# Two-step inverse roots in three layer norms, and one load of expert results per block

**Trace summary.** One profiled execution on the slowest core, in us unless ns is written; L12 is line 12 of the kernel. 1 busy time (PEld: TensorE's weight loads), 2 busy tenths in 40 slices (PEclk: granted clock), 3 DMA queues, 4 the chain that ended last, 5 costly groups with the idle time before them and its releaser, 6 DMA issues.

```text
span 816.2 us, 12603 instructions
## 1 busy us (share of the span) xinstructions
PE 668.8 (82%) x3155; PEld 495.6 (61%) x3155; DVE 626.8 (77%) x1807; ACT 547.6 (67%) x1555; POOL 513.2 (63%) x469
## 2 busy tenths in 40 slices
PE   2123697999999999999699999897778889888991
PEld 1002474877878778778487777775545555556660
DVE  3798987889999999999979888956788785522532
ACT  4513454677988888887467777758777766666771
POOL 2954789798796987969754333542321556776651
PEclk9999999999999999999899999998899999999996
DMA  6600575756667557565366645214112322226425
GB/s 204 231 0 2 151 200 118 185 146 151 162 140 171 142 133 161 144 146 150 86 174 147 164 139 131 70 54 177 58 35 65 101 61 66 77 82 188 123 75 170
DMA packets 100310, 101.55 MB, mean 124 GB/s; under 512 B 8848, under 2 KB 76592, under 8 KB 100112
## 3 DMA queue, kind: packets, MB, share of 16 engines
q1 hardware_dynamic: 94160, 87.18, 41.5%
q0 software_dynamic: 6080, 13.58, 5.2%
HBM read 66.82 MB, written 33.90 MB: 123 GB/s over the span
## 4 chain that ended last, share of the span: by engine, by line
PE 31%; POOL 22%; DVE 22%; issue 11%; ACT 10%; DMA 2%; SPq 2%; DVEq 0%; POOLq 0%; ACTq 0%
POOL av_l L1921 10%; POOL zl_l L1927 5%; PE bank L624 4%; PE bank L625 4%; PE bank L631 4%; POOL planes L1980 3%; ACT terms L1729 3%; PE bank L551 3%; DVE osum_l L1042 2%; PE bank L865 2%; DVE z_l L1155 2%; PE bank L683 2%; POOL wqkvlo_l L1913 1%; PE bank L685 1%; PE bank L684 1%
## 5 line engine op out<-in xcount | busy, mean ns | idle before, releaser
L1927 POOL TENSOR_TENSOR zl_l<-z_l,zh_l 128x512 fp32r<-128x512 f32 x128 | 164.7, 1290 | 101.9 <-ACT zh_l L1679 101.5
L1729 ACT ACTIVATE terms<-bank,w_out_l 128x128 f32<-128x128 f32 x512 | 164.2, 503 | 47.5 <-PE bank L685 46.1
L1921 POOL TENSOR_TENSOR av_l<-sc_l,kd_l 128x512 f32<-128x512 f32 x124 | 149.5, 1232 | 22.8 <-ACT sc_l L1622 18.8
L624 PE MATMUL bank<-zh_l,wqkvhi_l 128*128 128x512 f32 x384 | 156.6, 408 | 6.3 <-ACT zh_l L1679 4.7
L625 PE MATMUL bank<-zh_l,wqkvlo_l 128*128 128x512 f32 x384 | 153.7, 400 | 0.0
L631 PE MATMUL bank<-zl_l,wqkvhi_l 128*128 128x512 f32 x384 | 115.4, 409 | 9.5 <-POOL zl_l L1927 9.2
L1980 POOL DMA_INDIRECT planes<-res_l,dest_l x78 | 76.5, 981 | 64.9 <-issue 31.3
L1679 ACT ACTIVATE zh_l<-z_l 128x512 fp32r<-128x512 f32 x128 | 85.1, 665 | 32.8 <-DVE z_l L1155 23.0
L1155 DVE TENSOR_TENSOR z_l<-bank,w_all_l 128x512 f32<-128x512 f32 x128 | 86.9, 680 | 6.3 <-POOL zl_l L1927 4.2
L1042 DVE TENSOR_REDUCE osum_l<-av_l 128x32 f32<-128x512 f32 x128 | 82.5, 677 | 11.8 <-POOL av_l L1921 11.6
L631 PEld LDWEIGHTS bank<-zl_l,wqkvhi_l 128*128 128x128 f32 x384 | 71.3, 192 | 32.7 <-POOL zl_l L1927 16.6
(11 more groups left out here) (283 smaller groups left out, 1472.7 us busy)
## 6 DMA issues: line engine op xcount, KB each, us to landing
w_all_l<-w_rows SPq DMA_DIRECT2D x128, 256.0 KB, 3.6
sorted<-zero_row SPq DMA_DIRECT2D x30, 585.0 KB, 7.4
xs_l<-sorted SPq DMA_DIRECT2D x78, 65.0 KB
pw_rows<-pw_row_l SPq DMA_DIRECT2D x32, 128.0 KB, 2.6
pw_l<-pw_rows SPq DMA_DIRECT2D x8, 512.0 KB, 4.0
parts_l<-planes SPq DMA_DIRECT2D x16, 256.0 KB, 5.3
w_ff_l<-in_w_ff SPq DMA_DIRECT2D x8, 384.0 KB, 5.9
xT_l<-in_xT SPq DMA_DIRECT2D x8, 256.0 KB, 4.0
```

Source lines behind the costliest of these rows:

```text
L624: e.matmul(bank[i], wqkv[0][:, k, i, :], zh[n % RING], start=k == 0, stop=False)
L1729: e.activation(terms[four // 2][:, :, n % 8], ob[:, col(i)], ACT.Copy, bias=0.0, scale=w_out[b % 2][:, j, n:n + 1]).then_inc(*out_act.up(b ...
L1921: e.tensor_tensor(dst, p, v, ALU.mult).then_inc(*av_made.up(av_count(b, n)[0], "av"))
L1927: e.tensor_tensor(zl[n % RING], z[n % 3], zh[n % RING].bitcast(F32), ALU.subtract).then_inc(*z_split.up(n, "z"))
```

**Starting point.**

| | us |
|---|---|
| median of 3 executions | 818.35 (817.64 to 820.2) |
| the profiled execution | 818.24 |
| its span, first to last instruction | 816.2 |

**Computes.**

```
def _ln(x, g, b):
    m = jnp.mean(x, axis=-1, keepdims=True)
    v = jnp.mean((x - m) ** 2, axis=-1, keepdims=True)
    return (x - m) * jax.lax.rsqrt(v + EPS) * g + b

h = _ln(x, pw_g[pathway_ids], pw_b[pathway_ids])      # norm 1, its tables
h = _ln(h, cp_g[compartment_ids], cp_b[compartment_ids])   # norm 2
...
h = jax.nn.silu(cat @ W1 + b1) @ W2 + b2              # then a norm of h: norm 3
...
y = sum over the token's 2 experts of weight * (silu(gate(t)) * up(t)) @ down
x = x + y
```

**Modification.** Two parts that have nothing to do with each other.

- `norm`: the three Newton steps (9 instructions) become one three-term step (4 instructions: y*y, times v, a polynomial factor, times y) and one Newton step (3 instructions). The constant factor 0.375 of the first is folded into the second's constants. 10 instructions with the shift become 8.
- The results: `planes` keeps a token's two results in neighbouring rows, and a partition's four tokens of a block next to each other, so that block b's results are 4 KB in one piece for each partition. `load_parts` is one transfer of 512 KB; the buffer `parts` has the tile ahead of the plane, and `add_result` reads every second piece of 512 bytes. Only the row numbers in `p2` change for the scatter.

```
@@ norm
-            for k in range(3):
-                e.scalar_tensor_tensor(out=a, in0=y, scalar=-0.5, in1=y, op0=ALU.mult, op1=ALU.mult).then_inc(
-                    *s.up(b, f"{pre}a{k}"))
...
-                e.tensor_tensor(a, a, v, ALU.mult).then_inc(*s.up(b, f"{pre}b{k}"))
...
-                e.scalar_tensor_tensor(out=y, in0=a, scalar=1.5, in1=y, op0=ALU.add, op1=ALU.mult).then_inc(
-                    *s.up(b, f"{pre}y{k}"))
...
+            e.tensor_tensor(a, y, y, ALU.mult).then_inc(*s.up(b, f"{pre}a0"))
...
+            e.tensor_tensor(a, a, v, ALU.mult).then_inc(*s.up(b, f"{pre}b0"))
...
+            e.scalar_tensor_tensor(out=a, in0=a, scalar=-10 / 3, in1=a, op0=ALU.add, op1=ALU.mult).then_inc(
+                *s.up(b, f"{pre}p0"))
...
+            e.scalar_tensor_tensor(out=y, in0=a, scalar=5.0, in1=y, op0=ALU.add, op1=ALU.mult).then_inc(
+                *s.up(b, f"{pre}y0"))
...
+            e.scalar_tensor_tensor(out=a, in0=y, scalar=-0.5 * 0.375 ** 3, in1=y, op0=ALU.mult, op1=ALU.mult).then_inc(
+                *s.up(b, f"{pre}a1"))
...
+            e.tensor_tensor(a, a, v, ALU.mult).then_inc(*s.up(b, f"{pre}b1"))
...
+            e.scalar_tensor_tensor(out=y, in0=a, scalar=1.5 * 0.375, in1=y, op0=ALU.add, op1=ALU.mult).then_inc(
+                *s.up(b, f"{pre}y1"))
@@ add_result (parts is now [P, TILES, 2, P])
-            w.wait_ge(parts_loaded[b % GROUP], 32 * (b // GROUP + 1))
+            w.wait_ge(parts_loaded[b % GROUP], 16 * (b // GROUP + 1))
-                e.tensor_tensor(x1[:, rows, :], x1[:, rows, :], parts[b % GROUP][:, i, :, :], ALU.add).then_inc(
+                e.tensor_tensor(x1[:, rows, :], x1[:, rows, :], parts[b % GROUP][:, :, i, :], ALU.add).then_inc(
@@ load_parts
-            for k in range(2):
-                first = PAD_ROWS + k * NTOK + b * BLK
-                e.dma_start(parts[b % GROUP][:, k, :, :], planes[first:first + BLK, :].rearrange(
-                    "(t p) d -> p t d", t=TILES)).then_inc(parts_loaded[b % GROUP], 16)
+            first = PAD_ROWS + 2 * b * BLK
+            e.dma_start(parts[b % GROUP].rearrange("p t k d -> p (t k d)"), planes[first:first + 2 * BLK, :].rearrange(
+                "(p n) d -> p (n d)", p=P)).then_inc(parts_loaded[b % GROUP], 16)
@@ layout
-    token, tile = np.arange(NTOK).reshape(NBLK * TILES, P).T, np.arange(MTILES)
+    place, tile = 2 * np.arange(NTOK).reshape(NBLK, P, TILES).transpose(1, 0, 2).reshape(P, -1), np.arange(MTILES)
-         PAD_ROWS + np.stack([token, token + NTOK], 2).reshape(P, -1),
+         PAD_ROWS + np.stack([place, place + 1], 2).reshape(P, -1),
```

More of the change, by code:

```diff
@@ L122 @@
 NORM = ["bn0", "bn1", "bn2", "bn3", "ag0", "ag1", "ag2", "ag3", "eps", "seed",
-        "a0", "b0", "y0", "a1", "b1", "y1", "a2", "b2", "y2", "shift"]
+        "a0", "b0", "p0", "y0", "a1", "b1", "y1", "shift"]
 OUT_STEPS = [step for j in range(TILES) for step in (f"half{j}", f"whole{j}")]
@@ L344, in build @@
     pw_row = [at(J, 0, "pw_row0", [P, 2 * P]), at(O, 0, "pw_row1", [P, 2 * P])]
-    parts = several(GROUP, O, 1, "parts", [P, 2, TILES, P])
+    parts = several(GROUP, O, 1, "parts", [P, TILES, 2, P])
     zero_row = whole("zero_row", [P, ROW])
@@ L1287, in norm @@
             w.wait_ge(*s.at(b, f"{pre}seed"))
-            for k in range(3):
-                e.scalar_tensor_tensor(out=a, in0=y, scalar=-0.5, in1=y, op0=ALU.mult, op1=ALU.mult).then_inc(
-                    *s.up(b, f"{pre}a{k}"))
-                yield True
-                w.wait_ge(*s.at(b, f"{pre}a{k}"))
-                e.tensor_tensor(a, a, v, ALU.mult).then_inc(*s.up(b, f"{pre}b{k}"))
-                yield True
-                w.wait_ge(*s.at(b, f"{pre}b{k}"))
-                e.scalar_tensor_tensor(out=y, in0=a, scalar=1.5, in1=y, op0=ALU.add, op1=ALU.mult).then_inc(
-                    *s.up(b, f"{pre}y{k}"))
-                yield True
-                w.wait_ge(*s.at(b, f"{pre}y{k}"))
+            e.tensor_tensor(a, y, y, ALU.mult).then_inc(*s.up(b, f"{pre}a0"))
+            yield True
+            w.wait_ge(*s.at(b, f"{pre}a0"))
+            e.tensor_tensor(a, a, v, ALU.mult).then_inc(*s.up(b, f"{pre}b0"))
+            yield True
+            w.wait_ge(*s.at(b, f"{pre}b0"))
+            e.scalar_tensor_tensor(out=a, in0=a, scalar=-10 / 3, in1=a, op0=ALU.add, op1=ALU.mult).then_inc(
+                *s.up(b, f"{pre}p0"))
+            yield True
+            w.wait_ge(*s.at(b, f"{pre}p0"))
+            e.scalar_tensor_tensor(out=y, in0=a, scalar=5.0, in1=y, op0=ALU.add, op1=ALU.mult).then_inc(
+                *s.up(b, f"{pre}y0"))
+            yield True
+            w.wait_ge(*s.at(b, f"{pre}y0"))
+            e.scalar_tensor_tensor(out=a, in0=y, scalar=-0.5 * 0.375 ** 3, in1=y, op0=ALU.mult, op1=ALU.mult).then_inc(
+                *s.up(b, f"{pre}a1"))
+            yield True
+            w.wait_ge(*s.at(b, f"{pre}a1"))
+            e.tensor_tensor(a, a, v, ALU.mult).then_inc(*s.up(b, f"{pre}b1"))
+            yield True
+            w.wait_ge(*s.at(b, f"{pre}b1"))
+            e.scalar_tensor_tensor(out=y, in0=a, scalar=1.5 * 0.375, in1=y, op0=ALU.add, op1=ALU.mult).then_inc(
+                *s.up(b, f"{pre}y1"))
+            yield True
+            w.wait_ge(*s.at(b, f"{pre}y1"))
             e.scalar_tensor_tensor(out=nr[:, 3, :], in0=mv[:, :, 0], scalar=-1.0, in1=y, op0=ALU.mult,
```

**Estimate beforehand.** No engine was taken to own the chain (PE 31%, POOL and DVE 22% each). The terms 3.5 + 1.6 + 2.2 + 1.5 = 8.8 us came off 818.35, giving 809.5 us; range 806.6 to 814.0 us.

**Outcome.** Faster: a run takes 1.2% less time than it did.

| | median us (executions) | ratio to the kernel before, 95% interval |
|---|---|---|
| before, the same chip | 818.0 (4: 817.57 to 820.2) | |
| after | 809.07 (4: 807.81 to 812.11) | 0.9877 (0.9849 to 0.9904) |
| after, on another chip beside the experiments | 808.47 (5: 806.59 to 812.37) | 0.9874 (0.9843 to 0.9905) |

The change takes off 9 to 10 us; 809.5 us had been forecast. The profiled execution of after is the slowest of its four, 812.11 us, and 1.91 us of that lie ahead of anything that was changed: the first norm's epsilon starts at 443.43 us, where it started at 441.52. The profiles are therefore compared stage by stage. First the page's head and the chain's shares by engine, kernel after, beside the earlier trace rows.

A forecast was written before the change was run, and what follows sets the result against it.

The forecast's parts named there:

- Norms on the chain, 606 to 693 us: First group's expert tiles beside the last blocks' conditioning: nine norms, 0.39 us shorter each, 3.5 us less, at least 1.8.
- Norms in layer 0: Second half of layer 0: four norms on the chain, 0.39 us shorter each, 1.6 us less, bounds 0 and 3.9.
- The third rival: Layer 0 norms: DVE's shift starts ahead of POOL's split at two norms, 2.3 us more gained, 807.2 us; chance 0.13.
- Norms off the chain: The other 11 of 24 norms: no gain, since PE's and ACT's work hides them.
- The loads between the tiles: First group's result loads: fewer issues and larger pieces end DVE's 1.85 us wait, 2.2 us less, bounds 0 and 2.3.
- The loads at the end: Second group's result loads behind the last scatter: larger pieces load faster, 1.5 us less, bounds 0 and 2.0.
- The adds' new operand, the scatter: Adds reading every second 512-byte piece, and the scatter's new addresses: both costed at nothing.
- The first rival: Result loads: larger pieces move no faster, both load terms shrink to about 0.3 us, 813.0 us; chance 0.14.

The follow-up runs named there:

- the run with the norms alone: Kernel before with only the shorter inverse root in the norms, loads unchanged: 812.93 us, ratio 0.9889.
- two loads, every second 2 KB: Kernel before with the results' new places but two loads of 256 KB per block, each reading every second 2 KB: ratio 0.9983.
- the run by halves of the partitions: Kernel before with the results' new places in 4 KB pieces, two loads of 256 KB per block, one for each half of the partitions: ratio 1.0044.

**Why the prediction was right, and where not.**

The forecast was 809.5 us; 809.07 and 808.47 were measured. All four places on the chain gained, as forecast. But their sizes, read from the profiles, sum to 6.9 us (1.3 + 2.3 + 2.2 + 1.1) in place of 8.8, and 1.0 more stands in a stage that was costed at nothing. That the medians' gains, 8.9 and 10.3 us, come closer to 8.8 than the steps do is in part luck.

- **Norms on the chain, 606 to 693 us.** Forecast 3.5 us; the stage shows 2.3 (83.16 to 80.81), and in the run with the norms alone 3.3. The price of an instruction (0.195) and the count of three norms a block are right: 26.24 to 24.96 us is 1.28 for six instructions. All nine norms are still on the chain after.

  From one epsilon to the next, eight of the stage's nine intervals are 0.38 to 0.47 us shorter, as priced. The ninth (618.20 to 632.58 us before), in which PE is busy without a gap from 624 us on, is not: 14.38 us before, 14.36 with the norms alone, 15.36 after. So one norm's gain was absorbed.

  Another 1.0 us goes with a fall of the granted clock at 621.6 to 625.0 us, in just this interval (mean 0.89, and 0.99 before); a run with the old norms and a fall there (two loads, every second 2 KB) has 15.44. The kernel before has a fall too, at 615.0 to 618.4 us, but one interval earlier, where it took at most 0.2 us; the run with the norms alone has none from 606 to 700 us. Where a fall comes is a difference between executions, and I could only say that it might come.
- **Norms in layer 0.** Forecast 1.6 us; the stage shows 1.3, and with the norms alone only 0.5. Four norms were on the chain, at 441.52, 453.75, 514.22 and 524.22 us; after, that at 453.75 no longer is, and PE carries the chain there. The third rival, that DVE escapes POOL, came true just where it was looked for: the norm at 453.75 us took 4.10 from epsilon to the end of the shift, and 2.72 after, with a shift of 0.16 us ahead of POOL's split. But the next norm comes only 0.5 us earlier for it. (A missed collision is worth 1.15 - 0.16 = 1.0 us; the upper bound counted 1.15.) With the norms alone POOL came earlier and held another instruction of that norm for 1.13 us.

  A norm off the chain, at 485.88, and the one at 514.22 were each held twice by POOL, and only once after (4.57 to 3.03 us, and 4.58 to 3.07), yet the stage gained no more than 1.3. Of the second of these most of the time is not saved: its collision only moved on to the next instruction that meets POOL's split of z, the product at L1329, which takes 1.79 us in place of 0.68 (last row) and ends 5.18 us behind the epsilon, in place of 5.58. All engines in order of time, first the kernel before, then after:

```profile
486.50 1.31 POOL L1927 TENSOR_TENSOR zl_l<-z_l,zh_l 128x512 fp32r<-128x512 f32 x1 [2.02 <-ACT zh_l L1679]
...
486.68 1.14 DVE L1296 SCALAR_TENSOR_TENSOR rstd_l<-rstd_l 128x4 f32<-128x4 f32 x1
...
488.84 1.41 DVE L1296 SCALAR_TENSOR_TENSOR rstd_l<-rstd_l 128x4 f32<-128x4 f32 x1
...
488.94 1.29 POOL L1927 TENSOR_TENSOR zl_l<-z_l,zh_l 128x512 fp32r<-128x512 f32 x1
```

```profile
457.84 0.16 DVE L1313 SCALAR_TENSOR_TENSOR rstd_l<-mean_var_l,rstd_l 128x4 f32<-128x4 f32 x1
458.01 1.30 POOL L1940 TENSOR_TENSOR zl_l<-z_l,zh_l 128x512 fp32r<-128x512 f32 x1 [1.83 <-ACT zh_l L1692]
...
487.55 1.29 POOL L1940 TENSOR_TENSOR zl_l<-z_l,zh_l 128x512 fp32r<-128x512 f32 x1 [2.12 <-ACT zh_l L1692]
...
487.61 1.25 DVE L1302 SCALAR_TENSOR_TENSOR rstd_l<-rstd_l 128x4 f32<-128x4 f32 x1
...
518.66 1.79 DVE L1329 TENSOR_TENSOR pn_l<-xn_l,pw_l 128x512 f32<-128x512 f32 x1
```

  In each pair of the kernel before, and in that at 487.55 after, a small DVE instruction lasts until POOL's beside it ends. After, the norm at 486.42 is over before POOL's second split comes. At 488.84 DVE started 0.10 us ahead of POOL and was held all the same, so to be first by these start times, as the prediction had it, doesn't always keep DVE free.
- **Norms off the chain.** Costed at nothing; the stage from the eighth norm to 606 us shows 1.0 less at the same granted clock (0.87 from 525 to 606 us in both). Since seven executions with unchanged norms took 77.07 to 82.50 us for this stage, I can't call that gain shown.
- **The loads between the tiles.** Forecast 2.2 us. The stage shows that much (112.74 to 110.57), but the loads bring 1.7 to 1.8 of it: from the first group's first load to the second's the time falls from 61.00 us to 59.23 and 59.30, as the interval does from 3.96 to 2.20, and 0.56 us of the lost interval remain. The other 0.4 us lie ahead of the first load, where the loads can't act and the last norm still runs. The step behind it is half wrong: I put the rate of the row that I took it from the earlier trace rows down to the pieces, but that row had larger pieces and larger loads at once, 3 KB and 384 KB. Larger pieces in loads of 256 KB over all partitions gave 302 and 303 GB/s at this place. The change happens to alter both.
- **The loads at the end.** Forecast 1.5 us; 1.1 and 1.3 came (13.70 to 12.56 and 12.42). The rate was 372 and 364 GB/s in the window, not 391, and DVE still waits once between the adds.
- **The adds' new operand, the scatter.** Nothing, as forecast: 0.72 us an add, and the scatter's median stays at 0.957 us.
- **The first rival's rule.** Read as if 512 bytes were enough for line rate, it (the Trainium skill, DMA: Bandwidth & Descriptors, "Specifications") fails here: with the engines 0.96 busy or more, one load of 512 KB ran at 280 to 296 GB/s in 512-byte pieces and at 366 in pieces of 2 KB.

The stages sum to 1.3 + 1.0 + 2.3 + 2.2 + 1.1 = 7.9 us for this pair of profiles, and with the 1.9 us that after lost ahead of the change the spans differ by 6.0. The medians, 9 to 10 us apart, take that accident out.

**What to carry to other kernels.**

Count the dependent instructions of a small serial piece that lie on the chain, and take the interval from start to start as the price of each: where PE idled in every period the gain came in full here, and in the one interval where PE was busy to the end it did not come. When a transfer's rate is to rise, change the size of the pieces and the size of the load together and measure both alone; a row from another transfer that differs in two ways doesn't tell which counts. Judge parts of 1 to 3 us in a kernel of this spread stage by stage in the traces, against several executions of each stage.

**What was not expected of the hardware.**

Beside the load rate, which rose in full only with larger pieces and larger loads together, it is the size of the spread that goes with the clock. Windows over the same 81 us, the kernel before and then the run with one load in 512-byte pieces, whose instructions up to 606 us are the same:

```profile
525.00:606.00 81.00, 63.86 (x265) 44.94 (x264) 58.25 (x254) 55.82 (x165) 24.22 (x27) 0.87 0.22 76
```

```profile
525.00:606.00 81.00, 62.66 (x284) 43.51 (x283) 62.94 (x275) 59.86 (x180) 28.41 (x31) 0.94 0.25 82
```

At a mean granted clock of 0.94 PE got through 284 instructions, at 0.87 through 265; the stage took 77.07 us against 82.43. Between 1.00 (2.4 GHz) and 0.50 (1.2 GHz) a mean of 0.87 is 2 x 0.13 x 81 = 21 us at the lower level, 0.94 is 10 us. So the same program spends 11 us more or less at the lower clock in one place, and its time there differs by 5 us. That the clock alone makes this difference isn't shown, and the relation is not strict: the run by halves of the partitions, with a mean of 0.92, took 80.98 us. One of the falls, in the kernel before: PE was busy for 1.05 of the 3 us ahead of it.

```profile
550.00:553.00 3.00, 1.05 (x6) 0.65 (x5) 2.62 (x14) 2.93 (x9) 2.39 (x3) 1.00 1.02 377
553.00:556.00 3.00, 2.47 (x10) 1.55 (x9) 2.97 (x7) 2.79 (x9) 2.54 (x4) 0.59 1.02 400
```

The same view shows the engines at 377 and 400 GB/s while the expert weights are loaded. The shortened norms with their surplus of 3 us had a mean of 0.92 in that stretch. That the falls are rarer with shorter norms is not shown: the profiled executions of after have 0.87, as before.
